# Cross-attention with adaptive layer norm: the V projection placed ahead of Q, the K projection behind the step's second score block, and the split work reordered around them

## The chip, the cores and the metric

The kernel runs on one core of one Trainium2 chip. The metric is the device time of one execution in microseconds (us). The profile is one execution taken by the hardware profiler; its span runs from the first to the last instruction.

## The reference

`x` (128 batches, 64 rows, 128 features) attends to a context of the same shape with 16 heads of 8 features:

```python
def _ada_ln(x, c, W_ss, b_ss):
    h = (x - mu) / jnp.sqrt(var + EPS)
    scale, bias = jnp.split(jax.nn.silu(c) @ W_ss + b_ss, 2, axis=-1)
    return (1.0 + scale)[:, None, :] * h + bias[:, None, :]
xq, xkv = _ada_ln(x_q, t_vec, Wss_q, bss_q), _ada_ln(x_kv, t_vec, Wss_kv, bss_kv)
q = (xq @ Wq + bq).reshape(B, Lq, nh, dh)
kv = (xkv @ Wkv + bkv).reshape(B, Lkv, 2, nh, dh)
scores = jnp.einsum('bqhd,bkhd->bhqk', q, k) / jnp.sqrt(jnp.float32(dh))
attn = jax.nn.softmax(scores, axis=-1)
out = jnp.einsum('bhqk,bkhd->bqhd', attn, v).reshape(B, Lq, H)
return x_q + (out @ Wp + bp)
```

## The kernel before, in words

The 128 batches are cut into 16 groups of 8. A software pipeline runs over steps t = -3 to 17, and every engine has a hand-written program for one step (`step` in each block), so the order of the calls in `step` is the order of the engine's queue. In one step the kernel works on several groups at once:

- group t+3 (`norm`): row statistics, root and shift on GpSimd (`root_links`, L351), normalisation on ScalarE (`normalised_c`, `normalised_x`, L500 to L513), transposes on TensorE (L900) and the scaling into `cT` and `xT` on VectorE (`scaled`, L642);
- group t+2 (`prep`, t from -2 to 13): the projections K (L930, into PSUM bank C), Q (L940, bank A) and V (L969, bank A), the bias adds of K and Q on VectorE (`biased`, L650), the V copies into the ring of buffers `VB` on ScalarE (`v_operand`, L484), and the split of Q and K into three bf16 terms. The first term is a ScalarE copy (`first`, L474), the remainder is a GpSimd subtraction (`rest`, L383), the second term a ScalarE copy (`middle`, L479), the third a GpSimd subtraction (`last_part`, L392; for K in two halves, L405). VectorE spreads the first and second term of K over a block-diagonal buffer with two bf16 copies each (`spread`, L659, L668). SyncE then stacks the terms by DMA into `KS` and `QS` (`k_stack`, `q_stack`);
- group t (`maxima`): scores for the row maxima, eight blocks S (`scores_q`, L861), each reduced by VectorE (`maximum`, L671), and from these `nmax_b` on GpSimd (L426, L428), its transpose (L919) and its copy `nmaxT` (L524), which SyncE sends into `QS`;
- groups t-1 and t-2 (`early`, `late`): in eight slots, the scores with the maximum subtracted, T (`scores_k`, L830), the exponential on ScalarE (`exp`, L463), and the product with the values, O (`values`, L844). T and E have two buffers each, so the T of a slot waits for the exponential two slots back, and the O of slot s waits for the exponential of slot s-1;
- group t-2 (`late`): division (`divide`, L679, first half and second half), transpose of the result (L1004, here "OTt"), `OT` (L776), output projection (L1031), its copy `YP` (L560), the sum `Y` and the store.

The steps with both `prep` and `late` are t = 2 to 13, twelve of them; they are the ones whose order the change rewrites. In such a step the queues before are (digits are slots):

- TensorE: T0, T1, transposes of X, transpose of nmax, O0, S0, K, S1, Q, O1, T2, S2, O2, T3, O3, T4, S3, S4, O4, T5, V, S5, T6, O5, OTt, S6, O6, T7, O7, S7, transposes of C, output projection.
- ScalarE: exp 0, nmaxT, exp 1, first(K), exp 2, first(Q), exp 3, middle(K), exp 4, middle(Q), exp 5, four V copies, exp 6, normalise C and X, exp 7, YP.
- VectorE: statistics of X, xT, mean and variance, max 0, bias K, max 1, bias Q, spread(0), max 2, divide(0), max 3, spread(1), max 4, divide(1), max 5, OT, max 6, max 7, cT, statistics of C.
- GpSimd: rest(K), rest(Q), root_links, last_part(K), last_part(Q), nmax_b, Y, XB.
- SyncE: nmaxT into QS, store of Y, two loads, then the stacks of K and Q term by term.

`spread(0)` also holds VectorE until the last T of group t-2 is done (L665), which frees the `KS` buffer that the stack will overwrite. The OTt transposes wait for both halves of `divide` (L997, L998), and max 3 needs S3.

Of the kernel before, what the change touches and what calls it, by code (L numbers as in the profile page):

```python
# [5 lines left out]
def cross_attention_kernel(  # L6
# [57 lines left out]
    P = 128  # L64
# [10 lines left out]
    AROWS = SROWS + 4  # L75
    LINKS = 4
    RING = 4
    LAG = 3
    HC = DH + 1
    VC = 2 * HC  # L80
# [7 lines left out]
    with ctx:  # L88
# [46 lines left out]

        QS = [sb(f"QS{i}", [P, HP, COLS], bf16) for i in range(RING)]
        KS = [sb(f"KS{i}", [P, HP, GB, 2 * L], bf16) for i in range(RING)]
        VB = [sb(f"VB{i}", [P, GB, HP, VC]) for i in range(RING)]

        nmax = sb("nmax", [P, 2, HP, NP])  # L140
        nmax_b = sb("nmax_b", [P, 2, 2, HP * NP], bf16)
# [118 lines left out]
        def _(sp):  # L260
# [29 lines left out]
            def step(t, ring, load, norm, prep, maxima, early, late):  # L290
                def load_inputs():

                    sp.wait_ge(bstat_ready[0], t + 4)
                    sp.dma_start(C[:, ring], c_g[t + 4]).then_inc(c_in, 16)
                    sp.dma_start(X[:, ring], x_g[t + 4]).then_inc(x_in, 16)

                def k_stack(part):

                    if prep:
                        sp.wait_ge((kspread_ready[0], kspread_ready[1], lo_ready[1])[part], t + 3)  # L300
                        for term in range(TERMS):
                            if K_TERMS[term] == part:
                                sp.dma_start(KS[(ring + 2) % RING][term:SROWS:TERMS, :, :, :],
                                             kspread[:, part, :, :, :]).then_inc(k_in[part], 16)

                def q_stack(part):
                    if prep:
                        sp.wait_ge((hi_ready, mid_ready, lo_ready)[part][0], t + 3)
                        for term in range(TERMS):
                            if Q_TERMS[term] == part:  # L310
                                sp.dma_start(QS[(ring + 2) % RING][term:SROWS:TERMS, :, :],
                                             parts[:, 0, part, :]).then_inc(q_in[part], 16)
                if early:

                    sp.wait_ge(mT_ready, t)
                    sp.dma_start(QS[(ring - 1) % RING][SROWS:AROWS, :, :], nmaxT[:, :]).then_inc(m_in, 16)

                if since(t, 3):
                    sp.wait_ge(y_ready, t - 2)
                    sp.dma_start(o_g[t - 3], Y[:, :, :]).then_inc(y_out, 16)  # L320
                if load:
                    load_inputs()
                k_stack(0)
                q_stack(0)
                k_stack(1)
                q_stack(1)
                k_stack(2)
                q_stack(2)

            steps(sp, step)  # L330
            for k in range(2):
# [6 lines left out]
        def _(pool):  # L338
# [39 lines left out]
            clear_values(2)  # L378
            root_links(1)
            clear_values(3)  # L380

            def step(t, ring, load, norm, prep, maxima, early, late):
                def rest(i):  # L383
# [24 lines left out]
                                pool.wait_ge((lo_upper, lo_ready[1])[h2], t + 3)  # L408


                rest(1)
                rest(0)
                if norm and maxima:
                    root_links(t + 3)
                last_part(1)
                last_part(0)
                if t == -2:
                    root_links(2)
                if maxima:
# [8 lines left out]
                    nc.gpsimd.tensor_tensor(nmax_b[:, :, 1, :], each, nmax_b[:, :, 0, :],  # L428
                                            ALU.subtract).then_inc(nmax_lo, 1)
                if late and t <= GROUPS:  # L430
                    pool.wait_ge(yp_copied, t - 1)
                    pool.wait_ge(xb_ready, t - 1)
                    if since(t, 3):
                        pool.wait_ge(y_out, 16 * (t - 2))
                    nc.gpsimd.tensor_tensor(Y[:, :, :], YP[:, :, :], XB[:, (ring - 2) % RING],  # L435
                                            ALU.add).then_inc(y_ready, 1)
# [13 lines left out]
        def _(act):  # L450
# [20 lines left out]
            def step(t, ring, load, norm, prep, maxima, early, late):  # L471
# [12 lines left out]
                def v_operand(b):  # L484

                    v_src = A_ps[:, :].rearrange("p (n hp h2 d) -> p n hp h2 d", n=NP, hp=HP, h2=2)
                    v_dst = VB[new][:, :, :, :].rearrange("p (n b) hp c -> p n b hp c", b=2)
                    for h2 in range(2):
                        ins = nc.scalar.activation(  # L489
                            v_dst[64 * h2:64 * h2 + 64, :, b, :, h2 * HC:h2 * HC + DH],  # L490
                            v_src[64 * b:64 * b + 64, :, :, h2, :], ACT.Copy)
                    if b:
                        ins.then_inc(v_ready, 1)

                def exp_of_slot(slot):
                    g, j, behind = attended(t, slot)
# [27 lines left out]
                    nc.scalar.activation(nmaxT[:, :], A_ps[:, 0:P // 2].bitcast(bf16),  # L524
                                         ACT.Copy).then_inc(mT_ready, 1)
                exp_of_slot(1)
                if prep:
                    first(1)
                exp_of_slot(2)
                if prep:  # L530
                    first(0)
                if t == -1:
                    normalised_c()
                exp_of_slot(3)
                if prep:
                    middle(1)
                exp_of_slot(4)
                if prep:
                    middle(0)
                if t == -1:  # L540
                    normalised_x()
                exp_of_slot(5)
                if prep:
                    act.wait_ge(v_done, t + 3)
                    if not since(t, -1):
                        act.wait_ge(vb_ready, 2 * RING)
                    if late:
                        act.wait_ge(pv_done[HP - 1], t - 1)
                    v_operand(0)
                    v_operand(1)  # L550
                exp_of_slot(6)
                if norm and maxima:
                    normalised_c()
                    normalised_x()
                exp_of_slot(7)
                if late and t <= GROUPS:
                    act.wait_ge(yp_done, t - 1)
                    if since(t, 3):
# [7 lines left out]
        def _(dve):  # L566
# [74 lines left out]
            def step(t, ring, load, norm, prep, maxima, early, late):  # L641
# [17 lines left out]
                def spread(part, ready, g):  # L659

                    dve.wait_ge(ready[1], g + 1)
                    if since(g, 1):
                        dve.wait_ge(k_in[part], 16 * K_TERMS.count(part) * g)
                    if part == 0 and late:
                        dve.wait_ge(st_done[HP - 1], t - 1)  # L665
                    for h2 in range(2):
                        p = slice(64 * h2, 64 * h2 + 64)
                        ins = nc.vector.tensor_copy(kspread[p, part, :, h2, :], by_batch(parts[p, 1, part, :]))  # L668
# [79 lines left out]
                if norm and maxima:  # L748
                    mean_and_variance((ring + 3) % RING)
                maximum_of_slot(0)  # L750
                if prep:
                    biased(C_ps, 1, k_done, k_ready)
                maximum_of_slot(1)
                if prep and not maxima:
                    spread(0, hi_ready, t + 2)
                    biased(A_ps, 0, q_done, q_ready)
                    scaled(t + 3, C_ps, cT[:, (t + 1) % 2, :], 2, cT_done, v_done, 2, cT_ready)
                elif prep:
                    biased(A_ps, 0, q_done, q_ready)
                    spread(0, hi_ready, t + 2)  # L760
                maximum_of_slot(2)
                if late:
# [4 lines left out]
                maximum_of_slot(4)  # L767
                if late:
                    divide(1)
                maximum_of_slot(5)  # L770
                if late:

# [16 lines left out]
        def _(pe):  # L789
# [45 lines left out]
            def values(g, ring, j, prev):  # L835
# [5 lines left out]
                for n in range(NP):  # L841
                    at = (n * 4 + j % 4) * VC
                    for b in range(2):
                        ins = nc.tensor.matmul(O_ps[half][64 * b:64 * b + 64, at:at + VC],  # L844
                                               E[:, j % 2, (2 * n + b) * L:(2 * n + b + 1) * L],
                                               VB[ring][:, 2 * n + b, j, :], start=True, stop=True)
                ins.then_inc(pv_done[j], 1)

            def step(t, ring, load, norm, prep, maxima, early, late):
# [71 lines left out]
                                        ident_b[:, :]).then_inc(mT_done, 1)  # L921
                values_of_slot(0)
                maxima_of_slot(0)
                if prep:
                    if early and not late:
                        occupied(t, 2)
# [4 lines left out]
                maxima_of_slot(1)  # L931
                if prep:
                    pe.wait_ge(xT_ready, t + 3)
                    if early:
# [5 lines left out]
                    nc.tensor.matmul(A_ps[:, :], wq_r[:, :], xT[:, :], start=True, stop=True).then_inc(q_done, 1)  # L940
                if prep and not maxima:
                    occupied(t, 4)
                    pe.wait_ge(cn_ready, t + 4)
# [20 lines left out]
                if prep:  # L964
                    if not maxima:
                        occupied(t, 3)
                    pe.wait_ge(q_ready, t + 3)
                    for n in range(NP):
                        ins = nc.tensor.matmul(A_ps[:, n * H:(n + 1) * H], cT[:, t % 2, n * P:(n + 1) * P],  # L969
                                               wkv[:, H:2 * H], start=True, stop=True)  # L970
                    ins.then_inc(v_done, 1)
                maxima_of_slot(5)
                scores_of_slot(6)
                values_of_slot(5)
# [45 lines left out]
                if late:  # L1020
                    pe.wait_ge(ot_ready, t - 1)
                    if prep:
                        pe.wait_ge(v_ready, t + 3)
                    elif early:
                        pe.wait_ge(mT_ready, t)
                    else:
# [36 lines left out]
```

## Time and profile before

| what | value |
|---|---|
| runs | 305.59, 306.08, 310.84 us; median 306.08 |
| profiled execution, its own time | 305.26 us |
| its span | 303.5 us |
| mean granted TensorE clock | 0.988 of full speed |
| one step of the steady stretch | about 15.8 us |

The span lies 1.8 us under the execution's own time. Engines in the rows: PE is TensorE, DVE VectorE, ACT ScalarE, POOL GpSimd, SPq the queue of SyncE. Busy time is the time in which an instruction is recorded on the engine; queued instructions overlap a little, so the distance from start to start is shorter than the length shown. L numbers are lines of the kernel.

### The profile page before, as it was taken

The numbers are of one execution on the slowest core, as the hardware profiler recorded it, in microseconds if no ns is written. First come the engines' busy times: TensorE is split into PE (matmuls) and PEld (weight loads), VectorE is DVE, ScalarE is ACT, GpSimd is POOL, SyncE is SP. The second block draws the span as 40 slices with busy tenths as digits, with TensorE's granted clock in tenths as the row PEclk, the third lists the DMA queues.
The fourth block names the chain that finished last, engine by engine and source line by source line (L and its number), as shares of the span: only waits on it lengthen the run. The fifth ranks groups of instructions, "written<-read, shape, count | busy, mean of one in ns | idle before, by whom it ended". The sixth has DMA issues, their size and how long they took to land.

```text
span 303.5 us, 13840 instructions
## 1 busy us (share of the span) xinstructions
PE 269.9 (89%) x5771; PEld 205.6 (68%) x5771; DVE 228.9 (75%) x609; ACT 194.2 (64%) x417; POOL 183.9 (61%) x232
## 2 busy tenths in 40 slices
PE   5974599989898999999999999899999998999995
PEld 2631344476868686858686877768686867888673
DVE  7875597689788888888888979797978778657113
ACT  2463647295858586867777786958595865553540
POOL 7849659663848585858576776767676764320210
PEclk9999599999999999999999999999999999999999
DMA  6749989994979888888978797969693949410102
GB/s 170 203 50 201 224 234 240 220 213 118 230 192 211 188 218 213 191 211 198 202 216 194 207 201 196 223 185 235 161 250 86 237 112 239 112 31 14 41 4 69
DMA packets 57309, 52.66 MB, mean 174 GB/s; under 512 B 7072, under 2 KB 44832, under 8 KB 57248
## 3 DMA queue, kind: packets, MB, share of 16 engines
q1 hardware_dynamic: 57248, 51.79, 71.9%
q8 instruction: 45, 0.74, 1.1%
q14 instruction: 16, 0.13, 0.2%
HBM read 9.05 MB, written 4.19 MB: 44 GB/s over the span
## 4 chain that ended last, share of the span: by engine, by line
PE 47%; ACT 22%; DVE 15%; issue 7%; DMA 4%; SPq 2%; POOL 1%; DVEq 0%; ACTq 0%; POOLq 0%
ACT XN L457 12%; PE O L844 10%; PE T L830 7%; ACT VB L489 5%; PE bankC L930 5%; PE bankA L940 5%; PE bankA L969 5%; ACT E L469 4%; PE S L861 4%; DVE kspread L668 4%; DVE nmax L675 3%; PE bankC L900 3%; PE O L801 3%; DVE xT L647 3%; DMA KS<-kspread 2%
## 5 line engine op out<-in xcount | busy, mean ns | idle before, releaser
L469 ACT ACTIVATE E<-T 128x512 f32<-128x512 f32 x128 | 75.6, 593 | 39.5 <-PE T L830 31.6
L675 DVE TENSOR_REDUCE nmax<-S 128x8 f32<-128x512 f32 x128 | 87.2, 685 | 18.0 <-PE S L861 16.9
L844 PE MATMUL O<-VB,E 128*64 128x18 f32 x2048 | 80.8, 211 | 5.5 <-DVE ON L687 4.5
L844 PEld LDWEIGHTS O<-VB,E 128*64 128x64 f32 x2048 | 71.7, 138 | 19.3 <-issue 18.1
L389 POOL TENSOR_TENSOR qk_res<-qk,parts 128x512 f32<-128x512 f32 x32 | 37.2, 1163 | 43.9 <-ACT parts L477 43.9
L830 PE MATMUL T<-QS,KS 100*64 100x64 bf16 x2048 | 55.4, 197 | 1.6 <-ACT E L469 0.5
L861 PE MATMUL S<-KS,QS 96*64 96x128 bf16 x1024 | 50.9, 223 | 0.8 <-DVE nmax L675 0.7
L830 PEld LDWEIGHTS T<-QS,KS 100*64 100x64 bf16 x2048 | 44.3, 112 | 8.8 <-issue 3.9
L861 PEld LDWEIGHTS S<-KS,QS 96*64 96x64 bf16 x1024 | 34.3, 109 | 19.0 <-issue 16.2
L477 ACT ACTIVATE parts<-qk 128x512 bf16<-128x512 f32 x32 | 20.0, 626 | 34.2 <-DVE qk L656 34.2
L405 POOL TENSOR_TENSOR kspread<-qk_res,parts 64x512 bf16<-64x512 f32 x32 | 37.0, 1156 | 2.7 <-DMA KS<-kspread 1.0
L668 DVE COPY kspread<-parts 64x512 bf16<-64x512 bf16 x64 | 29.6, 462 | 8.6 <-DMA KS<-kspread 3.2
L435 POOL TENSOR_TENSOR Y<-YP,XB 128x512 f32<-128x512 f32 x15 | 19.1, 1271 | 28.1 <-ACT YP L560 28.1
L457 ACT ACTIVATE XN<-C,shift,rstd 128x128 f32<-128x128 f32 x64 | 26.2, 481 | 8.8 <-POOL shift L362 8.8
L489 ACT ACTIVATE VB<-bankA 64x256 f32<-64x256 f32 x64 | 25.5, 398 | 8.1 <-PE bankA L969 7.6
L900 PE MATMUL bankC<-ident,XN 128*128 128x128 f32 x112 | 18.7, 290 | 12.3 <-ACT XN L457 12.3
L801 PE MATMUL O<-ident_b 128*128 128x512 bf16 x83 | 25.2, 429 | 1.9 <-POOL ident_b L343 1.9
L359 POOL TENSOR_TENSOR rstd<-var_eps,minus_half 128x8 f32<-128x8 f32 x16 | 26.4, 1652 | 0.0
L457 ACT ACTIVATE XN<-X,shift,rstd 128x128 f32<-128x128 f32 x64 | 26.1, 480 | 0.0
L900 PEld LDWEIGHTS bankC<-ident,XN 128*128 128x128 f32 x112 | 12.3, 143 | 16.1 <-ACT XN L457 14.9
L426 POOL TENSOR_TENSOR nmax_b<-nmax,unit 128x64 bf16<-128x64 f32 x16 | 5.1, 320 | 27.5 <-DVE nmax L675 27.5
L482 ACT ACTIVATE parts<-qk_res 128x512 bf16<-128x512 f32 x32 | 20.1, 631 | 1.6 <-POOL qk_res L389 1.6
(91 smaller groups left out, 368.5 us busy)
## 6 DMA issues: line engine op xcount, KB each, us to landing
KS<-kspread SPq DMA_DIRECT2D x96, 256.0 KB, 5.1
QS<-parts SPq DMA_DIRECT2D x96, 128.0 KB, 4.3
C<-in_ctx_dram SPq DMA_DIRECT2D x16, 256.0 KB, 3.7
X<-in_x_dram SPq DMA_DIRECT2D x16, 256.0 KB, 4.2
out_dram<-Y SPq DMA_DIRECT2D x15, 256.0 KB, 3.0
QS<-nmaxT SPq DMA_DIRECT2D x16, 32.0 KB
KS<-head_ones SPq DMA_DIRECT2D x4, 64.0 KB
out_dram<-Y SPq DMA_DIRECT2D x2, 128.0 KB, 1.9
```

The lines of the kernel that those rows point to most:

```text
L389: nc.gpsimd.tensor_tensor(qk_res[:, i, :], qk[:, i, :], parts[:, i, 0, :], ALU.subtract).then_inc(res_ready[i], 1)
L405: nc.gpsimd.tensor_tensor(kspread[p, 2, :, h2, :], by_batch(qk_res[p, 1, :]), by_batch(parts[p, 1, 1, :]), ALU.subtract).then_inc((lo_uppe ...
L457: ins = nc.scalar.activation(XN[:, n0 + n, :], inputs[:, ring, n, :], ACT.Identity, bias=shift[:, ring, n0 + n:n0 + n + 1], scale=rstd[:, ...
L469: nc.scalar.activation(E[:, j % 2, :], T_ps[j % 2][:, :], ACT.Exp, scale=SCALE).then_inc(exp_done[j], 1)
L489: ins = nc.scalar.activation(v_dst[64 * h2:64 * h2 + 64, :, b, :, h2 * HC:h2 * HC + DH], v_src[64 * b:64 * b + 64, :, :, h2, :], ACT.Copy)
L668: ins = nc.vector.tensor_copy(kspread[p, part, :, h2, :], by_batch(parts[p, 1, part, :]))
L675: nc.vector.tensor_reduce(nmax[:, :, j, :].rearrange("p h n -> p n h"), S_ps[j % 2][:, :].rearrange("p (n h k) -> p n h k", n=NP, h=2), AX ...
L801: nc.tensor.matmul(bank[:, :], ident_b[:, :], ident_b[:, :].unsqueeze(1).to_broadcast([P, 4, P]), start=True, stop=True)
L830: ins = nc.tensor.matmul(T_ps[j % 2][64 * h2:64 * h2 + 64, b * L:(b + 1) * L], KS[ring][0:AROWS, j, b, h2 * L:(h2 + 1) * L], QS[ring][0:AR ...
L844: ins = nc.tensor.matmul(O_ps[half][64 * b:64 * b + 64, at:at + VC], E[:, j % 2, (2 * n + b) * L:(2 * n + b + 1) * L], VB[ring][:, 2 * n + ...
L861: ins = nc.tensor.matmul(S_ps[j % 2][64 * b:64 * b + 64, n * 2 * L:(n + 1) * 2 * L], QS[ring][0:SROWS, j, c:c + L], KS[ring][0:SROWS, j, 2 ...
L900: ins = nc.tensor.transpose(bank[:, n * P:(n + 1) * P], XN[:, n0 + n, :], ident[:, :])
```

## The change

In the twelve steps TensorE runs S0, S1, K, V where it ran S0, K, S1, Q, and Q takes V's old place behind T5. ScalarE's order becomes exp 0, nmaxT, exp 1, first(K), V copies, exp 2, exp 3, middle(K), exp 4, normalise C, exp 5, first(Q), exp 6, normalise X, middle(Q), exp 7, YP. VectorE's becomes ... max 0, max 1, bias K, spread(0), max 2, divide(0), max 3, spread(1), max 4, divide(1), bias Q, max 5 and on as before. GpSimd's becomes root_links, rest(K), last_part(K), rest(Q), nmax_b, last_part(Q), Y, XB. SyncE stacks all K terms, then all Q terms, and takes over the wait for the last T of group t-2. `VB` has five buffers in place of four, the fifth is cleared once in the prologue.

```diff
+    VRING = 5
-        VB = [sb(f"VB{i}", [P, GB, HP, VC]) for i in range(RING)]
+        VB = [sb(f"VB{i}", [P, GB, HP, VC]) for i in range(VRING)]
@@ sync step
-                k_stack(0)
-                q_stack(0)
...
+                if prep and late:
+                    sp.wait_ge(st_done[HP - 1], t - 1)
+                    for part in range(3):
+                        k_stack(part)
+                    for part in range(3):
+                        q_stack(part)
...
@@ gpsimd
+            clear_values(4)
-                rest(1)
-                rest(0)
-                if norm and maxima:
-                    root_links(t + 3)
-                last_part(1)
-                last_part(0)
+                steady = prep and late
+                if steady:
+                    if norm:
+                        root_links(t + 3)
+                    rest(1)
+                    last_part(1)
+                    rest(0)
...
                     nc.gpsimd.tensor_tensor(nmax_b[:, :, 1, :], each, nmax_b[:, :, 0, :],
                                             ALU.subtract).then_inc(nmax_lo, 1)
+                if steady:
+                    last_part(0)
@@ scalar step
+                def values_copied():
+                    act.wait_ge(v_done, t + 3)
+                    if t + 2 < VRING:
+                        act.wait_ge(vb_ready, 2 * (t + 3))
+                    if since(t, 3):
+                        act.wait_ge(pv_done[HP - 1], t - 2)
+                    v_operand(0)
+                    v_operand(1)
...
                 exp_of_slot(1)
+                if prep and late:
                     first(1)
+                    values_copied()
+                    exp_of_slot(2)
+                    exp_of_slot(3)
+                    middle(1)
+                    exp_of_slot(4)
+                    if norm:
+                        normalised_c()
+                    exp_of_slot(5)
                     first(0)
+                    exp_of_slot(6)
+                    if norm:
+                        normalised_x()
                     middle(0)
+                    exp_of_slot(7)
@@ vector step
-                    if part == 0 and late:
-                        dve.wait_ge(st_done[HP - 1], t - 1)
...
                 maximum_of_slot(0)
-                if prep:
+                if prep and not late:
                     biased(C_ps, 1, k_done, k_ready)
                 maximum_of_slot(1)
+                if prep and late:
+                    biased(C_ps, 1, k_done, k_ready)
...
                 elif prep:
-                    biased(A_ps, 0, q_done, q_ready)
+                    if not late:
+                        biased(A_ps, 0, q_done, q_ready)
                     spread(0, hi_ready, t + 2)
...
                     divide(1)
+                if prep and late:
+                    biased(A_ps, 0, q_done, q_ready)
@@ tensor step
+                def queries():
                     pe.wait_ge(xT_ready, t + 3)
+                    if late:
+                        pe.wait_ge(v_ready, t + 3)
...
+                def value_rows():
+                    if late:
+                        pe.wait_ge(mT_ready, t)
...
+                maxima_of_slot(1)
+                if prep and late:
+                    keys()
+                    value_rows()
+                elif prep:
+                    queries()
...
-                    pe.wait_ge(q_ready, t + 3)
-                    for n in range(NP):
...
+                    if late:
+                        queries()
+                    else:
+                        value_rows()
@@ the output projection
                     if prep:
-                        pe.wait_ge(v_ready, t + 3)
+                        pe.wait_ge(q_ready, t + 3)
```

## Rows read from the trace of the kernel before

**Rows 1.** The page: busy time, share of the span and instructions of each engine

```profile
PE 269.9 (89%) x5771; PEld 205.6 (68%) x5771; DVE 228.9 (75%) x609; ACT 194.2 (64%) x417; POOL 183.9 (61%) x232
```

**Rows 2.** Chain that ended last, one steady step: start, length, what

```profile
131.87 0.44 PE T L830 x16
...
133.10 0.70 DVE xT L647
...
135.04 0.35 PE S L861 x8
...
140.42 0.27 PE T L830 x16
...
148.91 0.70 DVE xT L647
```

**Rows 3.** TensorE's timeline, same step: start, length, instruction [idle before]

```profile
133.94 1.10 PE L930 MATMUL bankC<-cT,wk_r 128*128 128x512 f32 x2 [0.15 <-DVE xT L647]
...
138.04 0.65 PE L844 MATMUL O<-VB,E 128*64 128x18 f32 x16
...
138.76 0.64 PE L861 MATMUL S<-KS,QS 96*64 96x128 bf16 x16
139.78 0.65 PE L844 MATMUL O<-VB,E 128*64 128x18 f32 x16 [0.37 <-DVE ON L687]
...
140.62 1.16 PE L969 MATMUL bankA<-wkv,cT 128*128 128x128 f32 x8
...
144.29 0.63 PE L844 MATMUL O<-VB,E 128*64 128x18 f32 x16
144.76 0.42 PE L861 MATMUL S<-KS,QS 96*64 96x128 bf16 x8
145.66 0.66 PE L900 MATMUL bankC<-ident,XN 128*128 128x128 f32 x4 [0.48 <-ACT XN L457]
146.15 1.06 PE L1031 MATMUL bankA<-wp,OT 128*128 128x128 f32 x8
147.13 0.98 PE L830 MATMUL T<-QS,KS 100*64 100x64 bf16 x32
```

**Rows 4.** ScalarE's timeline, same step

```profile
138.34 0.59 ACT L469 ACTIVATE E<-T 128x512 f32<-128x512 f32 x1
138.82 0.63 ACT L482 ACTIVATE parts<-qk_res 128x512 bf16<-128x512 f32 x1
...
141.81 1.63 ACT L489 ACTIVATE VB<-bankA 64x256 f32<-64x256 f32 x4 [0.49 <-PE bankA L969]
...
145.51 1.64 ACT L457 ACTIVATE XN<-X,shift,rstd 128x128 f32<-128x128 f32 x4
```

**Rows 5.** VectorE's timeline, same step

```profile
134.26 0.66 DVE L675 TENSOR_REDUCE nmax<-S 128x8 f32<-128x512 f32 x1
...
139.55 0.68 DVE L675 TENSOR_REDUCE nmax<-S 128x8 f32<-128x512 f32 x1
140.14 0.58 DVE L668 COPY kspread<-parts 64x512 bf16<-64x512 bf16 x2
140.75 0.69 DVE L675 TENSOR_REDUCE nmax<-S 128x8 f32<-128x512 f32 x1
...
141.74 0.42 DVE L687 TENSOR_TENSOR ON<-O,rden 128x256 f32<-128x256 f32 x1
```

**Rows 6.** GpSimd's timeline, same step

```profile
140.03 1.64 POOL L359 TENSOR_TENSOR rstd<-var_eps,minus_half 128x8 f32<-128x8 f32 x1
```

**Rows 7.** VectorE's and GpSimd's timelines where the two meet, steps t = 1 and t = 13

```profile
61.09 2.50 DVE L668 COPY kspread<-parts 64x512 bf16<-64x512 bf16 x2
...
250.89 2.09 DVE L668 COPY kspread<-parts 64x512 bf16<-64x512 bf16 x2
...
250.46 2.38 POOL L405 TENSOR_TENSOR kspread<-qk_res,parts 64x512 bf16<-64x512 f32 x2
```

**Rows 8.** The page: DMA issues, KB each, median us to landing

```profile
KS<-kspread SPq DMA_DIRECT2D x96, 256.0 KB, 5.1
```

More of the change, by code:

```diff
@@ L322, in step @@
                     load_inputs()
-                k_stack(0)
-                q_stack(0)
[L325 to L328, printed above, removed]
+                if prep and late:
[5 more added lines that the diff above has]
+                else:
+                    for part in range(3):
+                        k_stack(part)
+                        q_stack(part)
             steps(sp, step)
@@ L408, in last_part @@
                                 pool.wait_ge((lo_upper, lo_ready[1])[h2], t + 3)
-                rest(1)
-                rest(0)
-                if norm and maxima:
-                    root_links(t + 3)
-                last_part(1)
-                last_part(0)
+                steady = prep and late
[5 more added lines that the diff above has]
+                    rest(0)
+                else:
+                    rest(1)
+                    rest(0)
+                    if norm and maxima:
+                        root_links(t + 3)
+                    last_part(1)
+                    last_part(0)
                 if t == -2:
@@ L429, in step @@
                                             ALU.subtract).then_inc(nmax_lo, 1)
+                if steady:
+                    last_part(0)
                 if late and t <= GROUPS:
@@ L486, in v_operand @@
                     v_src = A_ps[:, :].rearrange("p (n hp h2 d) -> p n hp h2 d", n=NP, hp=HP, h2=2)
-                    v_dst = VB[new][:, :, :, :].rearrange("p (n b) hp c -> p n b hp c", b=2)
+                    v_dst = VB[(t + 2) % VRING][:, :, :, :].rearrange("p (n b) hp c -> p n b hp c", b=2)
                     for h2 in range(2):
@@ L526, in step @@
                 exp_of_slot(1)
-                if prep:
+                if prep and late:
                     first(1)
-                exp_of_slot(2)
-                if prep:
-                    first(0)
[L532 to L538, printed above, removed]
-                    middle(0)
-                if t == -1:
-                    normalised_x()
@@ L542, in step @@
[L542 to L554, printed above, removed]
@@ L555, in step @@
-                exp_of_slot(7)
+                    values_copied()
[6 more added lines that the diff above has]
+                    exp_of_slot(5)
+                    first(0)
+                    exp_of_slot(6)
+                    if norm:
+                        normalised_x()
+                    middle(0)
+                    exp_of_slot(7)
+                else:
+                    if prep:
+                        first(1)
+                    exp_of_slot(2)
+                    if prep:
+                        first(0)
+                    if t == -1:
+                        normalised_c()
+                    exp_of_slot(3)
+                    if prep:
+                        middle(1)
+                    exp_of_slot(4)
+                    if prep:
+                        middle(0)
+                    if t == -1:
+                        normalised_x()
+                    exp_of_slot(5)
+                    if prep:
+                        values_copied()
+                    exp_of_slot(6)
+                    if norm and maxima:
+                        normalised_c()
+                        normalised_x()
+                    exp_of_slot(7)
@@ L750, in step @@
                 maximum_of_slot(0)
-                if prep:
+                if prep and not late:
                     biased(C_ps, 1, k_done, k_ready)
                 maximum_of_slot(1)
+                if prep and late:
+                    biased(C_ps, 1, k_done, k_ready)
                 if prep and not maxima:
@@ L845, in values @@
                                                E[:, j % 2, (2 * n + b) * L:(2 * n + b + 1) * L],
-                                               VB[ring][:, 2 * n + b, j, :], start=True, stop=True)
+                                               VB[g % VRING][:, 2 * n + b, j, :], start=True, stop=True)
                 ins.then_inc(pv_done[j], 1)
@@ L923, in step, with keys @@
                 maxima_of_slot(0)
-                if prep:
-                    if early and not late:
-                        occupied(t, 2)
+                def keys():
                     pe.wait_ge(cT_ready, t + 3)
@@ L930, in step @@
                     nc.tensor.matmul(C_ps[:, :], wk_r[:, :], cT[:, t % 2, :], start=True, stop=True).then_inc(k_done, 1)
-                maxima_of_slot(1)
-                if prep:
+                if prep and not late:
+                    if early:
+                        occupied(t, 2)
+                    keys()
+                def queries():
                     pe.wait_ge(xT_ready, t + 3)
-                    if early:
+                    if late:
+                        pe.wait_ge(v_ready, t + 3)
+                    elif early:
                         pe.wait_ge(mT_ready, t)
@@ L940, in step @@
                     nc.tensor.matmul(A_ps[:, :], wq_r[:, :], xT[:, :], start=True, stop=True).then_inc(q_done, 1)
+                def value_rows():
+                    if late:
+                        pe.wait_ge(mT_ready, t)
+                    else:
+                        pe.wait_ge(q_ready, t + 3)
+                    for n in range(NP):
+                        ins = nc.tensor.matmul(A_ps[:, n * H:(n + 1) * H], cT[:, t % 2, n * P:(n + 1) * P],
+                                               wkv[:, H:2 * H], start=True, stop=True)
+                    ins.then_inc(v_done, 1)
+                maxima_of_slot(1)
+                if prep and late:
+                    keys()
+                    value_rows()
+                elif prep:
+                    queries()
                 if prep and not maxima:
@@ L966, in step @@
                         occupied(t, 3)
-                    pe.wait_ge(q_ready, t + 3)
-                    for n in range(NP):
-                        ins = nc.tensor.matmul(A_ps[:, n * H:(n + 1) * H], cT[:, t % 2, n * P:(n + 1) * P],
-                                               wkv[:, H:2 * H], start=True, stop=True)
-                    ins.then_inc(v_done, 1)
+                    if late:
+                        queries()
+                    else:
+                        value_rows()
                 maxima_of_slot(5)
@@ L1022, in step @@
                     if prep:
-                        pe.wait_ge(v_ready, t + 3)
+                        pe.wait_ge(q_ready, t + 3)
                     elif early:
```

## The prediction

> **What bounds the kernel now.** The page comes first: TensorE is busy for 89% of the span, VectorE 75%, the others around 60% [rows 1]. So TensorE is nearly the bound, and what can be won is only its idle time. The chain of waits repeats itself: `xT` starts at 133.10 and again at 148.91, one step of 15.81 us, and the chain changes engines many times in it [rows 2]. TensorE's timeline shows where it stands still in such a step: 0.15 before K (waiting for `xT`), 0.37 before O4 (waiting for the first half of the division), 0.48 before the transposes of C (waiting for the normalisation on ScalarE) [rows 3]. That is 1.0 us a step in all. The change goes for these three. The question is what new waits the new order makes.
>
> I follow one steady step with the start of `xT` on VectorE as zero (133.10 in the rows) and ask when the next `xT` starts. Engine to engine a semaphore costs 0.03 to 0.14 in the rows: K starts 0.14 after `xT` ends, O4 0.14 after the first half of ON; ScalarE and VectorE after TensorE I take at 0.03, and TensorE after ScalarE at 0.05.
>
> **K and V.** K started at 0.84 [rows 2, 3]. One more score block ahead of it costs 0.42 at most, with 0.15 of idle time to fall into; so K ends between 1.94 and 2.2. Either is early enough: VectorE now has max 0 at 1.16 and max 1 at 1.77 in front of bias K, at 0.61 each (the maximum and reciprocal at 140.75 to 141.74 take 0.99, of which 0.61 is the maximum) [rows 5], so bias K runs from 2.38 to 3.07. first(K) on ScalarE runs from 3.10 to 3.73 (0.63, the next can start 0.52 after its start) [rows 4]. V follows K and ends by 3.3 (1.16 long) [rows 3]. The first wait, 0.15 before K, is gone; bias K is some 0.4 later than before, and TensorE does not wait for it.
>
> **The V copies in front of exp 2.** Four copies take 1.63 [rows 4]: 3.62 to 5.25. Before, exp 2 stood well ahead of them. Now it runs from 5.27 to 5.86. O3 waits for it and so starts at 5.91, where it started at 4.94 (138.04) [rows 3]: a new wait of about 1 us on TensorE. The copies are not extra work, they have moved from an easy place (behind exp 5) to one where TensorE is waiting. The old wait at O4 goes, since the division is no longer the last to come: spread(0) is done by 4.4 and the first half of ON by 5.8, before O3. From O3 to S3 is 0.72 and S3 takes 0.42 [rows 3], so S3 ends at 7.05.
>
> **spread(1) against GpSimd.** max 3 starts at 7.08 and spread(1) would start 0.59 later [rows 5], at 7.67. What does GpSimd do then? On ScalarE exp 3 follows exp 2 after 0.48 and middle(K) after another 0.48 [rows 4]: it runs from 6.23 to 6.86. root_links and rest(K) are ahead of it and done (GpSimd is free of XB by about 2.5 and rest(K) needs first(K) only). So last_part(K) starts at once, at 7.00, and its two halves occupy 7.00 to 9.38 (2.38) [rows 7]. spread(1) falls into the middle of it.
> The trace has this meeting twice. In steady steps spread(1) took 0.58, with the small rstd operation on GpSimd beside it [rows 5, 6]. In t = 13 the same two copies took 2.09: they began at 250.89, inside the two halves that ran from 250.46 to 252.84, and ended at 252.98, 0.14 after the second. In t = 1 they took 2.50 [rows 7]. The old order kept the two apart, because root_links and rest(Q) stood in front of last_part(K). The new order puts them together in every step, and the t = 13 case shows what comes: the copies end at 9.38 + 0.14 = 9.52 in place of 8.25.
> The Trainium skill has the reason (page "SBUF — State Buffer", section "Who interferes with whom"): a VectorE copy in a two-port mode and a GpSimd instruction lock a shared pair of ports against each other, for the whole instruction. The rows agree that the copies wait, but they end 0.14 after GpSimd's half, where a copy that only began then would need its full 0.29 (half of 0.58). By the letter of the rule the step would be 0.15 longer still, 1.8 us in twelve. The rule also names every GpSimd instruction that reads SBUF, and the rstd row beside undisturbed copies speaks against that.
>
> **What is late next.** max 4 starts at 9.54; ON's second half follows at 10.53 (0.99) and lasts to 10.95 [rows 5]. Then bias Q, which the change has put behind this divide, 10.88 to 11.57. first(Q) starts at 11.60, exp 6 at 12.12 and ends at 12.71. O7 waits for it: 12.76. (The other way to O7 is OTt, which waits for ON: 11.09, then 0.49 for the transposes, 0.42, 0.47 and 0.27 for S6, O6 and T7, 12.74. Both come together.) O7 was at 11.19 [rows 3].
> From there TensorE is free: S7 at 13.23 (0.47 on), transposes of C at 13.58 (0.35 for S when the next is ready [rows 2]; the old 0.48 wait is gone, as C is normalised behind exp 4), projection at 14.07 (0.49), T0 at 15.05 (0.98), T1 at 15.32 (0.27), next `xT` 1.23 after T1: 16.55 [rows 2, 3]. T1 needs exp 7: exp 6 at 12.12, normalise X at 12.60 (1.64 long [rows 4]), middle(Q) at 14.12, exp 7 from 14.64 to 15.23. It is in time by 0.1.
> So the step is 16.55 where it was 15.81: 0.74 longer. In sum: three waits and the wait for exp 7 removed, 1.0 to 1.3; added, 1.0 at O3, and 0.9 at O7. Over twelve steps, 8.9 us. The twelfth, t = 13, has no normalisation and had the clash before as well; it gains less from the change and has the same new wait, so I count it like the others.
>
> **Edits at nothing.** The fifth `VB` buffer needs a clear on GpSimd of some 1.5 us in the prologue, hidden by its wait for the first terms; without that cover it would cost up to 1.5 once. The K stacks start with SyncE's wait for the last T (about 3.9), earlier than spread(0) ends; that wait hides behind it. The Q stacks are late by several us, but their group is first used a step later. Between 0 and 0.5 us in all.
>
> **The sum.** 305.26 + 8.9 = 314.2 us on the profiled execution's own time. The median of the runs is 0.8 above that execution, so I put the median after at 315.0.
>
> **The rivals.**
> - The copies are not held through both halves (the other side). If the first copy gets through between GpSimd's halves and the second follows it, spread(1) ends at 8.6; if neither is held, at 8.25. O7 comes 3.24 after spread(1) until TensorE's own order rules (11.6: O4 at 7.1, and 4.5 to O7 as before [rows 3]). Held once: O7 at 11.84, step 15.62, 12 x 0.19 = 2.3 gained, 303.0 us. Not held: step 15.4, 4.9 gained, 300.4 us. The old step of 15.81 is reached when spread(1) ends at 8.8: later than that the change loses. For it: GpSimd would have to start last_part(K) 0.7 later than worked out, and both starts hang on exp 2, so an error in exp 2 moves both alike. Against it: both rows of the meeting show both halves suffered.
> - The `nmaxT` DMA comes late. SyncE now issues the last Q stack behind last_part(Q), which stands behind nmax_b, which needs max 7 (ends 14.4). With nmax_b priced like a short VectorE operation (0.4 twice) and last_part(Q) like a half of last_part(K) (1.19) it is 16.4, plus some 0.6 for the issue: `nmaxT` is issued at about 0.5 of the next step instead of 0.2. T3 needs it, and can be as late as 5.6 without harm since O3 waits for exp 2. Before, T3 at about 4.7 never waited, so it lands within 4.5; a K stack takes 5.1 [rows 8]. If it is slowed as much as a K stack and by its queue, 6.1 comes out: 0.5 a step, 6 us more, 320 us.
> - TensorE makes up for nothing and VectorE's order (statistics in front of `xT`) adds 0.2 a step: 317 us. It belongs to the range of the forecast.
>
> **How the numbers follow.** Forecast 0.70, with 311 to 318 as its own range; copies held once 0.13, not held 0.08; `nmaxT` late 0.09. The likeliest gives 315.0. The range of 8 in 10 takes in the copies held once at its lower end and most of the late DMA: 303 to 320. About 2% (6.1 us, below 300.0 or above 312.2) is what a measurement of this kernel can tell from no change. Slower by over 2%: the forecast without its lowest part, 0.61, and the DMA, 0.09, so 0.70. Faster: half of "not held", 0.04. Within 2%: 0.26.
>
> **What would show it.** In the profile after: `xT` starts 16.5 us apart; the first copy of spread(1) begins inside L405's first half and the pair lasts about 1.9; O3 idles about 1 us on exp 2; O7 (or OTt before it) idles on ScalarE or on ON; no wait before K, O4 and the C transposes. It would be wrong if spread(1) took 0.6, if middle(K) came so late that VectorE is first, or if T3 waited for `nmaxT`.

## The result, and the profile after

| | before | after |
|---|---|---|
| median of the runs | 306.59 us (4 runs) | 324.19 us (4 runs, 321.77 to 325.65) |
| ratio, 95% interval | | 1.0568 (1.0497 to 1.0638) |
| profiled execution, its span | 305.26, 303.5 us | 325.65, 323.9 us |
| mean granted TensorE clock of the profiled execution | 0.988 | 0.921 |

The change makes the kernel 5.7% slower: the sign was forecast, twice the forecast distance was measured. The profiled execution is 20.4 us longer than the one of before. Some executions of a kernel, the one before too, run at a lower clock and take longer than its others; the ratios leave these out, so a median below can lie higher than its ratio says, and there the lowest time is given too.

The page's slices of time show what the forecast did not have. PEclk is the granted clock in tenths of full speed, 40 slices:

```profile
PEclk9978799999969959995989999999858999999999
```

Before, the line is all 9 but for one slice. The windows view of the stretch from the first to the last `xT` start of the twelve steps has the same in one row (stretch, its length, busy time of PE, PEld, DVE, ACT and POOL with instruction counts, granted clock, DMA share, GB/s):

```profile
69.34:263.19 193.85, 174.19 (x3878) 144.41 (x3875) 152.52 (x399) 131.25 (x285) 119.11 (x142) 0.89 0.68 178
```

The same stretch takes 173.95 us before (69.91 to 243.86, clock 1.00). So 19.9 of the 20.4 us are in here, eleven steps from `xT` to `xT`. VectorE's timeline gives these steps:

```profile
124.03 0.69 DVE L684 TENSOR_TENSOR xT<-bankC,ada 128x512 f32<-128x512 f32 x1 [0.85 <-PE bankC L940]
...
140.54 0.69 DVE L684 TENSOR_TENSOR xT<-bankC,ada 128x512 f32<-128x512 f32 x1
...
158.89 0.69 DVE L684 TENSOR_TENSOR xT<-bankC,ada 128x512 f32<-128x512 f32 x1
```

One step of 16.51 us, and behind it one of 18.35. The others are 16.49, 18.35, 19.85, 16.88, 16.48, 16.81, 16.49, 21.33 and 16.31 us. There are two kinds, and they have two causes. Six steps have the clock at 1.00 throughout (16.31 to 16.51, and one of 16.81; the same step is 0.36 longer than its neighbours before the change too), in the other five (16.88 to 21.33) it falls.

**The 16.5 us steps are the forecast ones.** TensorE's and VectorE's timelines of the step that begins at 124.03:

```profile
128.22 0.44 PE L870 MATMUL T<-QS,KS 100*64 100x64 bf16 x16
129.90 0.65 PE L884 MATMUL O<-VB,E 128*64 128x18 f32 x16 [1.24 <-ACT E L485]
...
133.47 0.63 PE L884 MATMUL O<-VB,E 128*64 128x18 f32 x16
135.02 0.63 PE L1064 MATMUL bankC<-ident,ON 128*128 128x128 f32 x4 [0.92 <-issue]
...
136.71 0.65 PE L884 MATMUL O<-VB,E 128*64 128x18 f32 x16
```

```profile
131.71 1.76 DVE L703 COPY kspread<-parts 64x512 bf16<-64x512 bf16 x2
133.50 0.69 DVE L710 TENSOR_REDUCE nmax<-S 128x8 f32<-128x512 f32 x1
134.11 0.35 DVE L718 RECIPROCAL rden<-O 128x32 f32<-128x32 f32 x1
134.49 0.42 DVE L722 TENSOR_TENSOR ON<-O,rden 128x256 f32<-128x256 f32 x1
```

```profile
130.93 2.39 POOL L411 TENSOR_TENSOR kspread<-qk_res,parts 64x512 bf16<-64x512 f32 x2 [1.57 <-ACT parts L498]
```

O3 starts 5.87 after `xT` (5.91 was worked out), GpSimd's third K term at 6.90 (7.00), spread(1) at 7.68 (7.67) and it lasts 1.76 in place of 0.58 [rows 5]; it ends 0.15 after GpSimd, as in [rows 7]. OTt stands still for 0.92 until ON is there, and O7 starts at 12.68 (12.76). The waits of [rows 3] before K, O4 and the C transposes are gone.

**The long steps are these at half clock.** TensorE's timeline in the step before that one (`xT` at 104.18), and two stretches of the windows view:

```profile
110.04 0.65 PE L884 MATMUL O<-VB,E 128*64 128x18 f32 x16 [1.24 <-ACT E L485]
...
112.04 1.84 PE L984 MATMUL bankA<-xT,wq_r 128*128 128x512 f32 x2
...
117.12 0.99 PE L884 MATMUL O<-VB,E 128*64 128x18 f32 x16
```

```profile
107.88:112.00 4.12, 2.88 (x120) 2.77 (x115) 2.72 (x7) 4.06 (x10) 2.88 (x4) 1.00 0.85 232
112.00:122.60 10.60, 10.60 (x133) 8.32 (x127) 7.81 (x17) 5.24 (x12) 4.26 (x6) 0.52 0.66 159
```

TensorE idles 1.24 us before O3, and two us later its clock is granted at 0.5, the lower of its two levels (1.2 GHz), for some ten us, though it is busy without a gap there. An O block lasts 0.99 in place of 0.65. The Trainium skill tells of such a fall after idling (page "TensorE: Matmul & The Clock Gate", section "HAM oscillation — how this bites in real kernels"), there behind longer waits; the trace agrees as to the order, idle first and slow after, but here 1.24 us stand in front of it.

All five falls of the stretch stand like this one: they begin between the end of the wait at O3 and 2.3 us behind it, and last 3.4 to 13.6 us. What the five steps have over 16.5 us adds up to 12.3 us. That the wait makes the fall had to be tried.

### The profile page after: what moved, and what is told of

It is laid out like the page before. It is cut to its first block, busy times and chain, and to the rows that moved or that the text cites. A ratio compares the mean times of both kernels' runs of the same rounds, so it can differ in the third digit from the quotient of the medians.

```text
span 323.9 us, 13858 instructions
## 1 busy us (share of the span) xinstructions
PE 284.2 (88%) x5771; PEld 220.8 (68%) x5771; DVE 237.3 (73%) x609; ACT 194.5 (60%) x417; POOL 185.4 (57%) x235
## 4 chain that ended last, share of the span: by engine, by line
PE 67%; ACT 11%; issue 6%; DMA 5%; DVE 5%; SPq 4%; POOL 1%; ACTq 0%; DVEq 0%; POOLq 0%
PE O L884 18%; PE S L901 9%; PE T L870 9%; PE bankA L984 6%; ACT VB L505 5%; PE bankC L940 4%; PE bankA L1091 4%; PE bankC L968 4%; PE bankA L992 4%; DMA KS<-kspread 3%; ACT E L485 3%; PE bankC L1064 3%; ACT XN L473 2%; SPq L312 2%; PE O L841 2%
## 5 line engine op out<-in xcount | busy, mean ns | idle before, releaser
L710 DVE TENSOR_REDUCE nmax<-S 128x8 f32<-128x512 f32 x128 | 86.2, 686 | 35.1 <-PE S L901 34.2
L884 PE MATMUL O<-VB,E 128*64 128x18 f32 x2048 | 85.9, 217 | 15.8 <-ACT E L485 15.0
L884 PEld LDWEIGHTS O<-VB,E 128*64 128x64 f32 x2048 | 76.8, 147 | 22.4 <-ACT E L485 16.6
L485 ACT ACTIVATE E<-T 128x512 f32<-128x512 f32 x128 | 74.1, 591 | 28.3 <-PE T L870 18.5
L703 DVE COPY kspread<-parts 64x512 bf16<-64x512 bf16 x64 | 42.4, 662 | 13.7 <-ACT parts L493 10.0
L901 PEld LDWEIGHTS S<-KS,QS 96*64 96x64 bf16 x1024 | 36.4, 116 | 21.6 <-issue 20.2
L870 PEld LDWEIGHTS T<-QS,KS 100*64 100x64 bf16 x2048 | 46.0, 117 | 7.3 <-issue 3.9
L364 POOL TENSOR_TENSOR rstd<-var_eps,minus_half 128x8 f32<-128x8 f32 x16 | 27.3, 1704 | 0.0
L992 PEld LDWEIGHTS bankA<-wkv,cT 128*128 128x128 f32 x128 | 18.1, 207 | 8.6 <-issue 6.0
L984 PE MATMUL bankA<-xT,wq_r 128*128 128x512 f32 x32 | 22.4, 788 | 0.4 <-DVE xT L684 0.4
```

Source lines behind the costliest of these rows:

```text
L485: nc.scalar.activation(E[:, j % 2, :], T_ps[j % 2][:, :], ACT.Exp, scale=SCALE).then_inc(exp_done[j], 1)
L710: nc.vector.tensor_reduce(nmax[:, :, j, :].rearrange("p h n -> p n h"), S_ps[j % 2][:, :].rearrange("p (n h k) -> p n h k", n=NP, h=2), AX ...
L870: ins = nc.tensor.matmul(T_ps[j % 2][64 * h2:64 * h2 + 64, b * L:(b + 1) * L], KS[ring][0:AROWS, j, b, h2 * L:(h2 + 1) * L], QS[ring][0:AR ...
L901: ins = nc.tensor.matmul(S_ps[j % 2][64 * b:64 * b + 64, n * 2 * L:(n + 1) * 2 * L], QS[ring][0:SROWS, j, c:c + L], KS[ring][0:SROWS, j, 2 ...
```

## The experiments

All were compared with the kernel before on the same chip. Of runs 1 and 2 only the steady stretch of the profile is read, because their profiled executions (322.74 and 323.89 us) lose their extra time behind it, where PEclk shows 5 in two slices.

**1. Fill TensorE's wait at O3.** Added to the changed kernel, between T3 and O3 of each steady step:

```diff
                     scores_of_slot(3)
+                    if late:
+                        for i in range(12):
+                            nc.tensor.matmul(O_ps[1][:, HALF:HALF + 224], ident_b[:, :], ...
                     values_of_slot(3)
```

> Edit: in the changed kernel, twelve short bf16 matmuls into an unread part of bank O1 (224 columns each, about 1.1 us together) stand on TensorE between T3 and O3, where it idles 1.24 us a step; nothing else moves. Theory A (the changed kernel's steps are 16.5 us as worked out, and the other 12 us or so come from TensorE's granted clock, which falls to half after idle stretches): the fall behind O3 goes, the mean clock rises from 0.92 to 0.97 or more, the time falls to 312 to 317 us although TensorE has more to do. Theory B (the long steps come from something else, such as late transfers, and the clock only follows): 322 us or more, long steps stay.

Median 315.2 us, lowest 313.79, as theory A had it; ratio 1.0289 (1.0232 to 1.0345). Its steady stretch, 69.58 to 251.22:

```profile
69.58:251.22 181.64, 170.88 (x4011) 142.89 (x4007) 152.58 (x399) 130.39 (x285) 119.30 (x142) 1.00 0.73 190
```

Eleven steps in 181.64 us, nine of them 16.49 to 16.51, clock 1.00. Nothing was removed, TensorE has 133 matmul records more in the stretch, and it is 12.2 us shorter than in the changed kernel. So the clock costs 12.2 of the 19.9 us, and the rest, 7.7, is what the forecast had as 8.1 (11 x 0.74).

**2. Fill the wait before OTt as well**, with four matmuls of 512 columns into bank C.

> Edit: as the run before, and four more matmuls (512 columns, bank C, about 0.85 us together) ahead of the transposes of the result, where TensorE idles 0.92 us. Theory A: nearly all steps are 16.5 us, mean clock 0.985 or more, 311 to 314 us. Theory B: 322 us or more. If only the first idle stretch matters to the clock, this run equals the run before.

314.03 us, ratio 1.0261 (1.0215 to 1.0307), stretch 181.63 us: no more than the first. With the wait at O3 filled, the 0.92 before OTt does not bring the clock down.

**3. V copies behind exp 3.**

```diff
                     first(1)
-                    values_copied()
                     exp_of_slot(2)
                     exp_of_slot(3)
+                    values_copied()
                     middle(1)
```

> Edit: in the changed kernel the four V copies stand behind exp 3 in place of in front of exp 2. Theory A: the 1.24 us at O3 goes, spread(1) now waits for middle(K) and meets GpSimd's third K term with its second copy only; steps of 15.8 to 16.1 us, hardly a fall of the clock (0.97 or more), 306 to 310 us. Rival (the clash of spread(1) with GpSimd is what costs, the place of the V copies nothing): 318 us or more.

The step was right, 15.95 to 15.98 us in five of eleven, the time was not: 320.05 us, ratio 1.0471 (1.0407 to 1.0536), clock 0.95; four steps are longer by 1.4 us or more, up to 18.73. The wait at O3 is gone, but another has grown, ahead of OTt:

```profile
147.75 0.63 PE L1064 MATMUL bankC<-ident,ON 128*128 128x128 f32 x4 [1.38 <-issue]
...
149.44 1.05 PE L884 MATMUL O<-VB,E 128*64 128x18 f32 x16
```

spread(1) now waits for middle(K). In this step it started at 144.74 and took 1.46, with GpSimd's halves beginning at 144.79: the first copy got through, the second was held. The clock falls at 149.3 and stays at 0.5 until 156.2. The other three long steps have the same wait (1.38 or 1.39), and the clock falls 0.8 to 2.1 us behind its end; two more waits of that length pass without a fall. So the fall is not tied to O3: 1.38 us ahead of OTt can do what 1.24 at O3 does. I had looked at O3 alone.

**4. A smaller third K term.** GpSimd computes one batch of eight of it in the steady steps and leaves the other seven out.

> Edit: in the changed kernel GpSimd computes the third K term for one batch of eight only in the twelve steady steps (an eighth of the work; the other seven keep older values), so that it is out of the way of spread(1). The 1.24 us at O3 stay. Theory A: spread(1) takes 0.6 us again, TensorE's wait before the transposes of the result goes, full-clock steps are 15.4 us; the clock still falls after O3 in some steps, so 301 to 311 us. Rival (the clash costs nothing, O3 costs all): 320 us or more.

Median 321.01 us, lowest 318.26; ratio 1.0463 (1.0374 to 1.0552): outside the expected range and inside the rival's. The steps speak against that rival all the same. spread(1) took 0.58 again and the full-clock step is 15.40 us, as expected, but of eleven steps one is that short and another 15.32; the wait of 1.24 at O3 is there in full, and the clock falls in the nine others, against five of eleven in the changed kernel. Eleven steps shorter by 1.1 us would give 12 us; the stretch is 188.46 us, 5.4 shorter than in the changed kernel, and the clock took the rest. Why it falls more often here stays open.

**5. Both prices removed, first try:** the fillers, and spread(1) moved far back, behind OT. **6. No filler:** that place of spread(1), V copies behind exp 3, ScalarE reordered.

> Edit: the changed kernel with the twelve filler matmuls between T3 and O3, and with spread(1) moved behind OT on VectorE, where GpSimd's third K term is over; nothing is left out. Theory A (two prices: the clash of spread(1) with GpSimd 1.1 us a step, the fall of the clock 12 us in all): spread(1) takes 0.6 us, steps of 15.4 us at full clock in nearly all of the twelve, 300 to 304 us. Rival (with the clock held, the clash costs nothing more): steps of 16.5 us, 314 us as with the filler alone.

> Edit: the changed kernel with the V copies behind exp 3, spread(1) behind OT, and on ScalarE exp 4, exp 5, first(Q), exp 6, normalise C, middle(Q), exp 7, normalise X; no filler. Theory A: no clash and no idle stretch of TensorE over 0.5 us; steps of 14.7 to 15.2 us at full clock, the clock hardly falls, 292 to 300 us. Rival (the clock falls because the new order as such keeps TensorE less evenly busy, whatever the length of its waits): 305 us or more.

Both came out far slower than theory A had them: median 366.16 us in run 5 (ratio 1.1971, 1.1923 to 1.2019) and 346.94 us in run 6 (1.1314, 1.1234 to 1.1394). The waits view of run 5 and SyncE's queue say why:

```profile
PE T L879 <- DMA QS<-nmaxT: 29.8, 12, 3.6
```

```profile
131.89 14.90 SPq L304 DMA_DIRECT2D KS<-kspread  x6
146.84 3.84 SPq L312 DMA_DIRECT2D QS<-parts  x6
150.73 0.58 SPq L317 DMA_DIRECT2D QS<-nmaxT  x1
```

The first line says that T blocks waited 29.8 us in all, 12 times, for the DMA of `nmaxT`. The queue shows why: the K stacks wait for spread(1), the six Q stacks stand behind them, and `nmaxT`, which T3 needs, behind these. T3 idles for 2.0 to 2.8 us in nine of the eleven steps (1.7 to 2.8 in seven steps of run 6), and in each of these the clock falls as well, at the end of that wait or up to 1.8 us behind it, though the place at O3 is filled in run 5. This is the rival "nmaxT late". The changed kernel does not have it: there TensorE waits for `nmaxT` once, 0.54 us at 283.35, behind the steady stretch.

**7. The wait alone, in the kernel before.** Three extra copies into a spare buffer on ScalarE, behind first(K):

```diff
                 if prep:
                     first(1)
+                    if late:
+                        for i in range(3):
+                            nc.scalar.activation(spare[:, i, :], qk[:, 1, :], ACT.Copy)
```

> Edit: the kernel before the change, with three extra copies of K's first term into a spare buffer on ScalarE behind first(K) (about 1.56 us, as long as the four V copies), so that exp 2 and with it O3 come later by about 1.1 us; all else as before. Theory A (a wait of about 1 us at O3 is enough to bring the clock down): full-clock steps 16.0 to 16.8 us, mean clock under 0.96, over 315 us. Rival (the clock falls only with the rest of the change): mean clock 0.98 or more, 308 to 315 us.

The rival's range was met, 310.55 us, ratio 1.0149 (1.007 to 1.0228), but the run tells little: O3 idled only 0.30 us and the steps stayed at 15.80 (stretch 173.94 us, 173.95 before), so in the old order exp 2 has most of that delay to spare. The extra time of the profiled execution lies outside the stretch: 2.9 us of it in front, where T waits 3.19 us for `nmaxT` at 61.37, before the first extra copy runs.

**8. The clash removed by a wait, O3 filled.** GpSimd starts its third K term when spread(1) is done; SyncE's order stays.

```diff
                         pool.wait_ge(mid_ready[i], t + 3)
+                        if late and i == 1:
+                            pool.wait_ge(kspread_ready[1], t + 3)
```

> Edit: the changed kernel with the twelve filler matmuls between T3 and O3, and in the twelve steps GpSimd starts the third K term only when spread(1) is done (one more wait, no more work); the queue of SyncE keeps its order. Theory A (clash 1.1 us a step, clock 12 us in all, late nmaxT only where spread(1) was moved far back): spread(1) 0.6 us, T3 does not wait for nmaxT, steps of 15.4 us at full clock, 300 to 303 us. Rival (with the clock held the clash costs nothing, another wait takes its place at once): steps of 16.5 us, 314 us.

Median 305.72 us, lowest 301.18, profiled 302.21 (these two are in the expected range, the median is not); ratio 0.9845 (0.9788 to 0.9901). spread(1) and GpSimd's term now follow each other:

```profile
124.37 0.58 DVE L705 COPY kspread<-parts 64x512 bf16<-64x512 bf16 x2
```

```profile
125.08 2.39 POOL L413 TENSOR_TENSOR kspread<-qk_res,parts 64x512 bf16<-64x512 f32 x2 [2.59 <-issue]
```

Eight of the eleven steps are 15.31 to 15.33 us. Against run 1 that is 1.18 us a step for the clash, with the clock at full speed in both.

**9. That wait, with the V copies behind exp 3 and max 4 ahead of spread(1); no filler.**

> Edit: the changed kernel with the V copies behind exp 3, max 4 ahead of spread(1), and GpSimd's third K term held until spread(1) is done; no filler. Theory A: no wait of TensorE over 0.5 us, steps of 14.9 to 15.2 us, mean clock 0.97 or more, 294 to 300 us, faster than both kernels. Rival (such an order is too tight for the transfers or the clock): T3 waits for nmaxT or the clock falls, 303 us or more.

Median 298.91 us, lowest 296.52; ratio 0.9728 (0.9662 to 0.9793): faster than both kernels, as theory A had it. Steps of 14.74 to 15.04 us with two of 15.3, and in the step from 114.98 to 129.90 the timeline of TensorE marks no idle time. Its stretch:

```profile
70.07:234.90 164.83, 159.15 (x3879) 131.57 (x3875) 139.82 (x399) 131.53 (x285) 119.31 (x142) 1.00 0.80 209
```

No filler is in this run, no wait in the stretch is longer than 0.42 us, and the clock is 1.00 in all eleven steps. So the clock stays up also where the waits are removed and not filled.

**10.** added a further reordering of ScalarE and of SyncE's Q stacks:

> Edit: as the run before, and on ScalarE exp 5 and half of normalise C in front of first(Q), exp 7 in front of normalise X, middle(Q) last; SyncE sends the second and third Q terms in the next step, behind nmaxT. Theory A: steps of 14.6 to 15.0 us, 290 to 297 us. Rival: the transfers of 3.1 MB a step or middle(Q) arriving late take the gain, 300 us or more.

Median 301.43 us, lowest 296.35; ratio 0.9741 (0.9632 to 0.985): steps from 14.63 to 16.23, no better than 9. The median misses theory A's range.

**11 and 12. A real wait in the kernel before**, five extra copies in place of three, without and with the fillers of run 1.

> Edit: the kernel before the change with five extra copies of K's first term on ScalarE behind first(K), two more than in the run with three, whose step stayed at 15.8 us with 0.30 us idle at O3. Nothing of the change is in it. Theory A (an idle stretch of TensorE of 1.2 us or more brings the granted clock down, whatever made it): O3 idles about 1.3 us, full-clock steps 16.1 to 16.8 us, in some steps the clock falls to half, mean clock under 0.96, over 318 us. Rival (the clock falls only in the changed order): mean clock 0.98, 309 to 317 us.

> Edit: as the run before, and the twelve filler matmuls between T3 and O3. Theory A: the same full-clock step of 16.1 to 16.8 us, mean clock 0.98, 309 to 317 us, faster than the run before although it has more work. Rival: no faster than the run before.

```profile
115.91 0.65 PE L848 MATMUL O<-VB,E 128*64 128x18 f32 x16 [1.34 <-ACT E L470]
...
132.65 1.04 PE L848 MATMUL O<-VB,E 128*64 128x18 f32 x16 [1.33 <-ACT E L470]
```

In run 11 O3 idles 1.34 us, and in the second of these rows the block is already slow (1.04). The shortest step is 16.75 us, the others go from 17.5 to 22.3, all ten with a fall of the clock; median 340.25 us, lowest 328.28. In run 12 nine of eleven steps are 16.73 to 16.76, clock 1.00 in all; median 326.54 us, lowest 319.81. The time of run 12 is above the expected 317, the order of the two is as theory A has it. Neither has a ratio. The steps are those of the profiled executions, 341.24 us at a clock of 0.889 in run 11 and 319.81 at 0.984 in run 12; at the low end 328.28 us (0.937) stand against 319.81 and 321.96 (0.973). Nothing of the change is in either: a wait of this length and its filling are enough.

## Why the prediction was right and wrong

- **What bounds it, and V and K:** right. The three old waits went, for 1.0 us a step.
- **V copies in front of exp 2:** right. The new wait at O3 is 1.24 (about 1.0 expected).
- **spread(1) against GpSimd:** right, and for the stated reason; the copies ended 0.15 after GpSimd (0.14 expected). Runs 1 and 8 give it 1.18 us a step (16.50 against 15.32, where the rival "not held" was worked out at 15.4). The Trainium skill's sentence that whoever issues first gets the shared ports (page "SBUF — State Buffer", section "Who interferes with whom") is borne out: in run 3 the copy that began 0.05 us before GpSimd got through and the next one did not.
- **What is late next:** right to 0.1 us: a step of 16.5 where 16.55 was worked out. O7 started at 12.68 just after exp 6, the chain over OTt was there at the same time, and T1 did not lose anything to exp 7, as said.
- **The rivals:** "held once" happened in run 3, where both start at the same time; "not held" in runs 4, 8, 9 and 10, where it was arranged; "nmaxT late" in runs 5 and 6. None of them happened in the changed kernel.
- **The step that failed:** the price of the wait at O3. "The V copies in front of exp 2" has the wait, "a new wait of about 1 us on TensorE", and the sum prices it by its own length alone; every length of TensorE behind it is taken from a trace whose clock stood at full speed, and neither the sum nor the rivals have a case in which TensorE slows down. What the runs showed in its place: behind this wait of 1.24 us the granted clock falls to 0.5 in five of the eleven steps, which costs 12.2 us over the stretch by run 1, more than all that I had worked out (8.9). With the wait filled the kernel takes 313.8 to 316.1 us, where the sum had 314.2. So the range of 303 to 320 was missed at its upper end for a reason, not by chance.

Why the clock falls behind some waits of 1.24 us and not behind others (in six of the eleven steps of the changed kernel it stays up) remains open: the granted clock is all that the trace shows of it.

## What to carry to other kernels

When a nearly full TensorE gets a new wait, price the wait and then ask what the granted clock does behind it; a few short matmuls into an unread part of a bank cost nothing there (the step stayed at 16.50 us) and show within one run which of the two it is. Removing the wait is better still (run 9). Before two engines are released by the same event, look at what each then does: if the pair is a bf16 copy on VectorE and a tensor operation on GpSimd, try one more wait that puts them in order; here it gave 1.18 us a step. And when an instruction moves back, its DMA moves back too, with all that stands behind it in that queue.

## What the runs showed of the hardware

- In the steady steps TensorE's clock fell to 0.5 behind waits of 1.24 us (changed kernel, run 4), 1.33 (run 11), 1.38 and 1.39 (run 3) and 1.7 to 2.8 (runs 5 and 6), from the end of the wait to 2.3 us behind it, but not behind each of them. In the changed kernel a fall lasted 3.4 to 13.6 us. One fall stands behind a shorter wait, 0.87 us just ahead of the first steady step of run 11; in run 7 a wait of 0.87 at the same place has none.
- In the steady steps of the kernel before and of runs 1, 2, 7, 8, 9, 10 and 12, where no wait is longer than 0.92 us, the clock stayed at 1.00.
- Filling the wait with work that nobody reads made the changed kernel 2.6% faster (ratio 1.0289 against 1.0568).
- GpSimd's rstd operation (1.65 us on 128x8) never held VectorE's bf16 copies in the steady steps. Its 64x512 tensor operation held every copy that began after it (1.76 us for the pair in place of 0.58), and let through a copy that began before it (run 3).
